# Three tables built on the chip, the first layer's weights on a second DMA queue, and their rounding split in two

### What does this kernel compute?

```
# token stage: 512 tokens of width 512, four layers, one head of 128
enc = one_hot(ids, 512) + sinusoidal_pe                  # pos
for wq, wk in layers:                                    # 4 x (512 x 128, 512 x 128)
    q, k = enc @ wq, enc @ wk
    sims = where(causal_mask, -1e9, (q @ k.T) / sqrt(128))
    enc = softmax(sims) @ enc
h = enc
h = h + attention(layernorm(h))          # 16 query heads, 2 key heads of 32
h = h + block(layernorm(h))              # attention with 16 heads of 128, then 8 experts, top 2
```

### Which lines change?

`iota` and a second ramp `ahead` (column minus row) are written by GpSimd; VectorE makes `ident` and the last 128 columns of `mask` from `ahead` by comparisons and clears the rest of `mask`. The loads of the three tables (256, 64 and 256 KB) are gone. `share` is loaded after the token weights, and is waited for only in a later stage. The first layer's weights (512 KB) are issued on ScalarE's queue. The rounding of these weights on ScalarE and its rest on VectorE go behind the first tile's `ET_h` and `ET_l`, each in two halves, and `project(0)` waits for one half at a time. `upper(0)` to `upper(3)` and `encode(1)` to `encode(3)` move within the slots.

```diff
@@ sync
             sp.dma_start(ids_i[:], ids_dram).then_inc(in_ids, 16)
-            sp.dma_start(iota[:], iota_dram).then_inc(in_tabs, 16)
             sp.dma_start(H[:, 0], pos_dram[0:P]).then_inc(in_pos[0], 16)
-            sp.dma_start(W_in[:, 0:1], w_view[:, 0:1]).then_inc(w_in[0], 16)
-            load_const(sp)
             for j in range(1, QT):
                 sp.dma_start(H[:, j], pos_dram[bass.ts(j, P)]).then_inc(in_pos[j], 16)
             sp.dma_start(W_in[:, 1:], w_view[:, 1:]).then_inc(w_in[1], 16)
+            load_share(sp)
@@ gpsimd
+            pool.iota(iota[:], [[1, D]], base=0, channel_multiplier=0, allow_small_or_imprecise_dtypes=True).then_inc(counted, 1)
+            pool.iota(ahead[:], [[1, P]], base=0, channel_multiplier=-1, allow_small_or_imprecise_dtypes=True).then_inc(counted, 1)
@@ tensor
-            pe.wait_ge(const_ready, 48)
+            pe.wait_ge(ident_ok, 1)
@@ project
-                if j == 0:
-                    pe.wait_ge(*((w_lo[1], l) if l else (w_lo[0], 1)))
+                if j == 0 and l:
+                    pe.wait_ge(w_lo[1], l)
                 pe.wait_ge(x_lo, u + 1)
                 pe.wait_ge(r_out, u)
                 for t in range(DT):
+                    if u == 0 and t % HALF == 0:
+                        pe.wait_ge(w_lo[0], t // HALF + 1)
@@ scalar
-            act.wait_ge(w_in[0], 16)
-            act.copy(W_h[:, 0], W_in[:, 0]).then_inc(w_hi, 1)
+            act.dma_start(W_in[:, 0:1], tok_w.rearrange("l (t p) n -> p l t n", p=P)[:, 0:1]).then_inc(w_in[0], 16)
-            upper(0)
@@ scalar, slot(s)
                     act.copy(ET_h[:].rearrange("p t n -> p (t n)"), X_bank[:]).then_inc(x_hi, 1)
+                if s == 0:
+                    act.wait_ge(w_in[0], 16)
+                    for i in range(2):
+                        act.copy(W_h[:, 0, bass.ts(i, HALF)], W_in[:, 0, bass.ts(i, HALF)]).then_inc(w_hi, 1)
...
+                if s < QT:
+                    upper(s)
...
-                if s + 1 < QT:
-                    upper(s + 1)
@@ vector
+            dve.memset(mask[:, 0:SEQ - P], 0.0).then_inc(mask_ok, 1)
+            dve.wait_ge(counted, 2)
+            dve.tensor_scalar(ident[:], ahead[:], 0.0, None, ALU.is_equal).then_inc(ident_ok, 1)
+            dve.tensor_scalar(mask[:, SEQ - P:], ahead[:], 0.0, MASKED, ALU.is_gt, ALU.mult).then_inc(mask_ok, 1)
             dve.wait_ge(in_ids, 16)
...
-            dve.wait_ge(in_tabs, 16)
             encode(0)
-            dve.wait_ge(w_hi, 1)
-            dve.tensor_tensor(W_l[:, 0], W_in[:, 0], W_h[:, 0].bitcast(F32), ALU.subtract).then_inc(w_lo[0], 1)
-            encode(1)
@@ vector, slot(s)
+                if s == 0:
+                    for i in range(2):
+                        t = bass.ts(i, HALF)
+                        dve.wait_ge(w_hi, i + 1)
+                        dve.tensor_tensor(W_l[:, 0, t], W_in[:, 0, t], W_h[:, 0, t].bitcast(F32), ALU.subtract).then_inc(w_lo[0], 1)
...
-                if s + 2 < QT:
-                    encode(s + 2)
+                if s + 1 < QT:
+                    encode(s + 1)
```

More of the change, by code:

```diff
@@ L72, in product, with token_stage @@
     return pe.matmul(out, a_h, b_h, start=False, stop=stop)
-def token_stage(nc, H, const, eps, eps_ok, load_const, weights, moments, first, tok_w, ids_dram, pos_dram, iota_dram):
+def token_stage(nc, H, const, eps, eps_ok, load_share, weights, moments, first, tok_w, ids_dram, pos_dram):
     SCALE = float(TOK_DQK) ** -0.5
@@ L84, in token_stage @@
     NR = 4
+    HALF = DT // 2
     PROJECT, SCORE, APPLY = 1, 2, 3
@@ L91, in token_stage @@
     CENTRE, TURN_FIRST, PROJECT_FIRST = U - 1, U, U + 1
-    ident, mask, const_ready = const
+    ident, mask, ident_ok, mask_ok = const
     with nc.cleanup_on_exit(), ExitStack() as ctx:
@@ L117, in token_stage @@
         O_bank = [m.bank(f"O_bank{i}") for i in range(2)]
-        in_ids, in_tabs, in_pos = m.sem("in_ids"), m.sem("in_tabs"), [m.sem(f"in_pos{j}") for j in range(QT)]
+        ahead = m.sb("ahead", [P, P])
+        in_ids, counted, in_pos = m.sem("in_ids"), m.sem("counted"), [m.sem(f"in_pos{j}") for j in range(QT)]
         w_in, w_hi, w_lo = [m.sem(f"w_in{i}") for i in range(2)], m.sem("w_hi"), [m.sem("w_lo_first"), m.sem("w_lo")]
@@ L167, in own_weights @@
             def own_weights(l):
-                pool.wait_ge(w_hi, l + 1)
+                pool.wait_ge(w_hi, l + 2)
                 pool.tensor_tensor(W_l[:, l], W_in[:, l], W_h[:, l].bitcast(F32), ALU.subtract).then_inc(w_lo[1], 1)
@@ L361, in slot @@
                     if v == 0:
-                        dve.wait_ge(const_ready, 48)
+                        dve.wait_ge(mask_ok, 2)
                     dve.wait_ge(s_done, v + 1)
@@ L417, in attention_stage @@
     SCALE = DH ** -0.5
-    ident, mask, const_ready = const
+    ident, mask, _, _ = const
     TURN, APPLY = 3, 5
@@ L886, in lower, with block_project @@
         pool.tensor_tensor(self.piece(self.W_l, i), self.piece(self.W_in, i), self.piece(self.W_h, i).bitcast(F32), ALU.subtract).then_inc(self.lo, 1)
-def block_project(nc, H, const, eps, moments, blk, own, ln1_dram, norm_dram, cos_dram, sin_dram, cosq_dram, sinq_dram, share, masks):
+def block_project(nc, H, const, eps, moments, blk, own, ln1_dram, norm_dram, cos_dram, sin_dram, cosq_dram, sinq_dram, share, share_in, masks):
     HQ, HKV, DH, RD = B_HQ, B_HKV, B_DH, B_RD
@@ L897, in block_project @@
     QUERIES = len(blk.QUERIES)
-    ident, _, const_ready = const
+    ident, _, _, _ = const
     BANKS = 6
@@ L1122, in factors @@
                     dve.tensor_scalar(own.X[:, n], own.H[:, n], few[:, n, MEAN:MEAN + 1], few[:, n, RSTD:RSTD + 1], ALU.subtract, ALU.mult).then_inc(x_ok, 1)
+            dve.wait_ge(share_in, 16)
             dve.tensor_copy(all_of(MEAN), moments.mv[:, :, 0]).then_inc(few_ok, 1)
@@ L1687, in bass_lm_tower @@
         eps = m.sb("eps", [P, 2])
-        const_ready, eps_ok = m.sem("const_ready"), m.sem("eps_ok")
-        const = ident, mask, const_ready
+        ident_ok, mask_ok, share_in, eps_ok = (m.sem(x) for x in ("ident_ok", "mask_ok", "share_in", "eps_ok"))
+        const = ident, mask, ident_ok, mask_ok
         token_moments, moments = Moments(nc, ctx, "mt"), Moments(nc, ctx, "ma")
@@ L1693, in bass_lm_tower, with load_share @@
             weights = AttentionWeights(nc, attn_ctx, attn_w, attn_wo, attn_b, cos32, sin32)
[L1695 to L1699, removed]
+            def load_share(sp):
+                sp.dma_start(share[:], share_d).then_inc(share_in, 16)
+            token_stage(nc, H, const, eps, eps_ok, load_share, weights, token_moments, first, tok_w, ids, pos)
             blk_ctx = ctx.enter_context(ExitStack())
@@ L1704, in bass_lm_tower @@
         masks = SlotMasks(nc, blk_ctx, (mask0_d, mask1_d))
-        block_project(nc, H, const, eps, moments, blk, own, ln1, blk_norm, cos64, sin64, cos_own, sin_own, share, masks)
+        block_project(nc, H, const, eps, moments, blk, own, ln1, blk_norm, cos64, sin64, cos_own, sin_own, share, share_in, masks)
         ew = ExpertWeights(nc, ctx, wg, wu, wd, ln2, router, rbias, before)
```

### What did one profiled run look like?

The page is one execution under the profiler, slowest core; times in us unless marked ns, Lnnn a source line. Parts: engine busy times, 40 slices in busy tenths (PEclk is TensorE's granted clock), DMA queues, the critical chain, the costliest instruction groups (busy, mean ns, idle before and its releaser), DMA issues. The chain is left out here.

```text
span 481.6 us, 7380 instructions; the slowest of 8 cores (474.6 to 481.6 us)
## 1 busy us (share of the span) xinstructions
PE 389.1 (81%) x2496; PEld 328.5 (68%) x2496; DVE 291.3 (60%) x688; ACT 238.0 (49%) x547; POOL 164.8 (34%) x108
## 2 busy tenths in 40 slices
PE   0799999767487789896199996678799968989995
PEld 0688989656375666665177884566687748989993
DVE  2465655634746778782556675798877635942422
ACT  2277775413656576963023443867455433463510
POOL 1255672001334243333003221395300000778750
PEclk9999999997778998998689999779899997899998
DMA  7910000008700000000610000690000009764001
GB/s 217 296 32 1 1 1 0 1 0 262 264 1 1 2 1 0 3 1 1 147 49 1 1 2 0 181 307 19 1 1 2 0 13 271 270 204 162 1 0 44
DMA packets 25060, 33.29 MB, mean 69 GB/s; under 512 B 4672, under 2 KB 15168, under 8 KB 24896
## 3 DMA queue, kind: packets, MB, share of 16 engines
q1 hardware_dynamic: 25024, 32.83, 22.6%
HBM read 32.30 MB, written 0.52 MB: 68 GB/s over the span
## 5 line engine op out<-in xcount | busy, mean ns | idle before, releaser
L757 DVE CUSTOM_DVE_ANT_0 at_Pr<-at_S_bank,all_mask 128x128 f32<-128x128 f32 (+3 forms) x64 | 30.7, 488 | 28.9 <-PE at_S_bank L609 28.7
L1477 POOL TENSOR_TENSOR ew_Wd_l<-ew_Wd_in,ew_Wd_h 128x1024 fp32r<-128x1024 f32 x8 | 19.9, 2487 | 69.0 <-ACT ew_Wd_h L1467 69.0
L886 POOL TENSOR_TENSOR bw_W_l<-bw_W_in,bw_W_h 128x1024 fp32r<-128x1024 f32 x12 | 28.5, 2374 | 41.6 <-DVE bw_W_h L882 41.6
L699 ACT ACTIVATE at_Pr<-at_Pr,at_least 128x128 f32<-128x128 f32 (+3 forms) x64 | 36.0, 562 | 8.8 <-DVE at_least L757 8.4
L1472 POOL TENSOR_TENSOR ew_W_l<-ew_W_in,ew_W_h 128x2048 fp32r<-128x2048 f32 x7 | 32.4, 4624 | 13.7 <-ACT ew_W_h L1462 13.7
L165 POOL TENSOR_TENSOR tok_E_l<-all_H,tok_E_h 128x512 fp32r<-128x512 f32 x16 | 21.3, 1333 | 45.2 <-ACT tok_E_h L325 24.6
L1346 ACT ACTIVATE ba_Pr<-ba_Pr,ba_least 128x256 f32<-128x256 f32 (+1 forms) x32 | 19.7, 617 | 26.6 <-DVE ba_least L1382 26.4
L615 PE MATMUL at_T_bank<-all_ident,at_Pr 128*128 128x128 f32 x160 | 29.5, 286 | 1.9 <-ACT at_Pr L699 1.2
L1388 DVE TENSOR_SCALAR ba_Pr<-ba_Pr,ba_rden 128x256 f32<-128x256 f32 (+1 forms) x32 | 28.9, 904 | 0.0
L70 PE MATMUL bp_bank<-bw_W_h,bp_XT_l 128*128 128x512 f32 x64 | 26.4, 413 | 0.6 <-DVE bp_XT_l L1147 0.6
L1304 PE MATMUL ba_T_bank<-all_ident,ba_Pr 128*128 128x128 f32 x96 | 17.2, 290 | 11.7 <-DVE ba_PT_l L1392 11.4
(11 more groups left out here) (269 smaller groups left out, 1360.1 us busy)
## 6 DMA issues: line engine op xcount, KB each, us to landing
bw_W_in<-in_blk_w SPq DMA_DIRECT2D x6, 1024.0 KB, 15.0
bw_W_in<-in_blk_wo SPq DMA_DIRECT2D x8, 512.0 KB, 10.0
ew_W_in<-in_wg SPq DMA_DIRECT2D x8, 512.0 KB, 7.2
ew_W_in<-in_wu SPq DMA_DIRECT2D x8, 512.0 KB, 8.5
ew_Wd_in<-in_wd SPq DMA_DIRECT2D x8, 512.0 KB, 8.3
tok_W_in<-in_tok_w SPq DMA_DIRECT2D x1, 1536.0 KB, 13.4
aw_W_in<-in_attn_w SPq DMA_DIRECT2D x1, 1280.0 KB, 17.9
bp_norm<-in_blk_norm SPq DMA_DIRECT2D x1, 1280.0 KB, 8.4
```

The source lines that it names most:

```text
L699: act.activation(Pr[s % NP][:, 0:n], Pr[s % NP][:, 0:n], ACT.Exp, bias=least[:, one], scale=-1.0, accum_out=den[:, j % 2, h:h + 1])\
L757: dve.tensor_tensor_reduce(out=Pr[s % NP][:, 0:n], in0=S_bank[s % 2][:, 0:n], in1=mask[:, SEQ - n:SEQ], scale=-SCALE, scalar=-MASKED, op0= ...
L886: pool.tensor_tensor(self.piece(self.W_l, i), self.piece(self.W_in, i), self.piece(self.W_h, i).bitcast(F32), ALU.subtract).then_inc(self. ...
```

### How long did it take before?

| | |
|---|---|
| median of three runs | 483.13 us |
| the profiled execution's own time | 483.46 us |
| its span on the slowest core (core 1) | 481.6 us |
| spans of the eight cores | 474.6 to 481.6 us |
| PE, DVE, ACT, POOL busy, of the span | 81%, 60%, 49%, 34% |
| PE busy in the first 10 us | 0.00 us |
| DMA rate in the first 10 us | 189 GB/s |

### Faster or slower?

About level: a run takes 0.41% less time than it did.

The changed kernel takes 481.90 us, the median of 13 runs, against 484.05 us for the kernel before on the same chips (13 runs): a ratio of 0.9959, 95% interval 0.9943 to 0.9975, by which it is about 2.0 us less. Ratios leave out runs in which the cores of one die showed a lower clock than the others, such as the one of these 13 that took 505.69 us. The forecast was 478.8 us, 4.3 us less. The profiled execution took 481.0 us, and its spans are 473.9 to 479.0 us on the eight cores (474.6 to 481.6 before).

The account below looks back on a forecast made before the run. The prediction took the first 14 us as the place of gain, where TensorE waits and everything behind it too: 4.9 less 0.4 less 0.2 is 4.3, so 483.1 goes to 478.8 us, range 476.3 to 481.2.

Parts of the forecast that it names:

- Nothing of the tables stays on the path: Start of the kernel: after the change nothing of the tables is loaded; before, first transposes waited until 10.04 us for constant loads.
- Tile 0 lands at 5.1 us although it shares the engines with the weights: Load of tile 0 of H, second in its queue: taken at 5.1 us instead of 6.37, encode(0) ending at 5.9.
- the forecast gain at the first projection (4.9): TensorE's first projection: forecast to start near 8.9 us, 4.9 us earlier than 13.81.
- The weights land near 7 us: First layer's weights: issued at about 0.8 us, competing with the tiles of H, they should land near 7 us.
- From tile 0 to the first projection 3.8 us: Tile 0 at 5.1, encode(0) to 5.9, transposes to 7.0, ET_h about 7.6, then weight halves; first projection near 8.9 us.
- 0.4 us lost behind it, by a late encode(3): Off the gain, some 0.4 us: encode(3) now stands at the end of a slot in which VectorE is late.
- 0.2 us for the clock: TensorE's fast clock level: some 0.5 us lost if it comes somewhat later in the work; entered in the sum as 0.2.
- Later stages shift as a whole: Stages after the start: they load far ahead of use, so they shift as a whole with the earlier start.

### Why was the prediction half right?

The prediction gave 478.8 us for the change, 4.3 us less; measured were 481.9 against 484.05, a ratio of 0.9959 (0.9943 to 0.9975), about 2.0 us less. The direction was right, the forecast gain was more than double the measured one, and the measured time lies outside its range of 476.3 to 481.2.

**The main cause.** The change gains because TensorE's first projection starts earlier, at 11.99 us instead of 13.98 (mean of the eight cores), and it gains only that much because it moves the load of the first weights, 512 KB, to a second DMA queue, 0.42 us ahead of tile 0 of the positions, which the whole start waits for. On every core most of the weights then move first, and the addition to tile 0 (`encode(0)`) starts 0.7 to 1.3 us after they have landed. With the weights' load alone put back on SyncE's queue behind tile 0, the addition to tile 0 starts at 4.94 us instead of 7.96, the first projection at 9.92 instead of 11.99, and the next stage 2.2 us sooner. Its ratio, 0.9923 (0.9882 to 0.9964), overlaps the changed kernel's, so this part is shown by the starts; the time is clear of the changed kernel's only with the slots of tiles 2 and 3 put back as well (0.9910, 0.9883 to 0.9938). Whether the second queue matters in itself, or only that the weights were issued ahead of tile 0, is not shown: no run issued them on ScalarE's queue behind tile 0. A further 1.1 us or so is lost behind the first projection, as tiles 2 and 3 are encoded and rounded a slot later.

- *Nothing of the tables stays on the path.* Right. They are ready at 1.98 us. Alone, this part of the change is worth 0.88 us at the first projection and nothing that the timing resolves (0.9989, 0.9969 to 1.0009), as the old order of the rounding holds the start up until the weights have come.
- *Tile 0 lands at 5.1 us although it shares the engines with the weights.* This is the step that failed. It was encoded at 7.96 us in the mean, 9.06 on the slowest core. The sharing was named and priced at nearly nothing, with no row behind it: `iota`, in second place of the lone queue before, took 3.5 us from its issue at 1.17 us (2.9 to 4.6 over the cores), which leaves 0.4 us for the weights beside it. 5.1 us is what the kernels with a single queue have (5.10, 4.94 and 5.17). Tile 0 was 2.9 us later than forecast, and that is the difference between the forecast gain at the first projection (4.9) and the measured one (2.0).
- *The weights land near 7 us.* Right in the mean (7.0), 8.34 on core 7, though before they stood behind `iota` and tile 0, and not behind `iota` alone as the forecast said; and of no use: in the changed kernel they are rounded 3.2 to 3.7 us after they land. They were sped up past what the path could take, at the price of what it did need.
- *From tile 0 to the first projection 3.8 us.* Nearly right: 4.03 on every core. The new order of the rounding (and of `encode(1)`, now behind it) brings the most of all parts: with the tables built on the chip and one queue, the first projection starts at 13.10 us in the old order and at 9.92 in the new one.
- *0.4 us lost behind it, by a late encode(3).* Too small, and the wrong wait. It is about 1.1 us up to the next stage, and 0.85 of it are read from rows: 0.6 because GpSimd comes to the second layer's weights only after the first layer's last rounded tile, which the change moved a slot back, and 0.25 for the third transposes, which wait for encode(2). Put back alone, these moves restore the stretch from the first projection to layer 1's first from 18.12 to 17.27 us, the value before, and that from the first projection to the next stage's first scores from 104.79 to 103.50 us in the mean of the cores (103.46 before).
- *0.2 us for the clock.* The mean of the one profiled execution gives 0.2 us too, from one core more with a late fast level. As the number of such cores is 1 to 4 of 8 in all the kernels run here, the agreement may be luck. On 3 of 8 cores before and 4 of 8 after, 256-column matmuls still start 0.21 us apart (the 1.2 GHz level) through the second projection and 0.12 us apart (2.4 GHz) only in the third; on the others already in the second. The granted clock is given as 1.00 for both stretches; it is the spacing that shows the level. It costs a core 1.5 to 1.8 us up to the next stage, so one core more of eight makes the 0.2 us, and it happens to cores with early and with late starts (10.21 and 13.09 us after).
- *Later stages shift as a whole.* True in the mean of the cores, not for each. The next stage's first scores come 0.66 us earlier and the spans end 2.2 us earlier, 478.2 to 476.0. The 1.5 us between lie in stages that the change does not touch, where cores that start the next stage at the same 116.8 us reach the one after it at 236.9 or at 239.2 already in the kernel before. How much of the 1.5 us is such scatter and how much follows from the shift, no run here tells. So the measured 2.0 us is near the 2.0 us won at the first projection without being the same 2.0 us: 1.3 of those were lost again on the way to the next stage.

With both costs taken out, that is with the first weights back on SyncE's queue and tiles 2 and 3 back in their earlier slots, the first projection starts at 9.97 us, the next stage 3.84 us earlier than before, and the ratio is 0.9910 (0.9883 to 0.9938): the gain that was predicted for the change exists in this program, but the change gives about half of it away.

### What carries over to other kernels?

In this kernel a load on a second queue did not run beside the first queue's loads, it was issued earlier and came first; so order the loads of a start by when the path needs them, over all queues, and issue the one with slack behind the one without. In a start that everything waits for, write down the chain of both operands: here 512 KB came more than 3 us before their use while 256 KB came 3 us late. And when work is moved back by one slot on one engine, look at what stands behind its consumer on a third engine's fixed order, not only at the consumer.

### What was not expected of the hardware?

- Here the two queues were not served evenly at first. On core 7 of the changed kernel the weights' queue had moved 243 packets by 4 us and the other, on which tile 0 was issued 0.42 us later, not one of tile 0; on core 5, the earliest, it was 0.50 MB against 0.11 MB in the same stretch.
- With two queues the landing of tile 0 scatters by 2.9 us between cores (encode(0) from 6.18 to 9.06), with one by 0.63 us in the kernel before (5.92 to 6.55) and in the kernel with both put back (4.81 to 5.44), but with one queue also by 1.9 with the weights alone put back and 2.0 with the tables alone. It goes in pairs of neighbours: in the kernel with the moves of tiles 2 and 3 alone taken back, whose transfers are the changed kernel's, cores 0 to 7 had 6.64 and 8.84, 5.93 and 8.67, 8.92 and 6.14, 8.77 and 6.17, in each pair one early and one late by 2.2 to 2.8 us. The Trainium skill, in "HBM Reference", section "Specifications (TRN2)", says that the two cores of a domain share its bandwidth; the pairs agree with that, but no run here loaded one core of a pair alone.
- `encode` of one tile takes 0.75 us alone and 1.75 to 1.81 us when a subtraction on GpSimd has started before it. Where `encode` starts first, it keeps its 0.74 us, and the subtraction that starts 0.3 to 0.4 us after it takes 1.47 to 1.61 us, against 1.27 to 1.36 for most of those that start first. All eight cores of the kernels before and after show it.
